# TensorE without the waits that its own earlier waits cover, in a post-norm transformer layer on 8 cores

## The edit

TensorE's program keeps, for four of its semaphores (exponentials, evictions, attention outputs, transposed outputs), the highest value that it has waited for, and leaves out a wait for that value or a lower one. For the weights of a projection only the first unit of a head pair waits. In a tile with several quarters on the diagonal only the first of them waits for the mask. The order of all other instructions is as it was. The parts that act in attention:

```diff
     def _new(self, *unit, bank=0):
         no = self.unit_no[unit] = len(self.units)
+        if unit[:2] not in {u[:2] for u in self.units}:
+            self.first_of.add(unit)
         self.units.append(unit)
...
         def tensor_program(pe):
+
+            seen_exp = seen_ev = seen_o = seen_ot = 0
+
             def project(unit, ps, first, last):
 
                 kind, a, i = unit
                 size = plan.size(unit)
                 if kind == 'K':
                     if first == 0:
-                        pe.wait_ge(sem_wk[a % 2], 16 * (a // 2 + 1))
+                        if unit in plan.first_of:
+                            pe.wait_ge(sem_wk[a % 2], 16 * (a // 2 + 1))
                         if a == 0 and i:
...
             def block_out(b):
 
+                nonlocal seen_o
                 if b == 0:
                     pe.wait_ge(sem_const, 16 * len(consts))
-                pe.wait_ge(sem_o, b + 1)
+                if b + 1 > seen_o:
+                    seen_o = b + 1
+                    pe.wait_ge(sem_o, b + 1)
...
             def scores(m):
-                if m >= 3:
+                nonlocal seen_exp, seen_ev
+                if m - 2 > seen_exp:
+                    seen_exp = m - 2
                     pe.wait_ge(sem_exp, m - 2)
-                elif m == 2:
-
+                if m == 2 and plan.nfirst > seen_ev:
+
+                    seen_ev = plan.nfirst
                     pe.wait_ge(sem_ev, plan.nfirst)
                 h = plan.tiles[m][0]
                 while h <= plan.tiles[m][-1]:
                     n = 2 if h < plan.tiles[m][-1] and plan.quarters[h + 1][:3] == (p, b, kc) else 1
                     for k in range(n):
                         for u in plan.for_scores.get(h + k, ()):
-                            pe.wait_ge(sem_ev, plan.done(*u))
+                            if plan.done(*u) > seen_ev:
+                                seen_ev = plan.done(*u)
+                                pe.wait_ge(sem_ev, plan.done(*u))
                     c, q = 128 * (h % 4), role.blocks[b][0] + 128 * qt
                     for i in range(2):
                         rows = slice(64 * i, 64 * i + 64)
                 inst.then_inc(sem_s, 1)
 
             def products(h):
+                nonlocal seen_exp, seen_ev, seen_o
                 p, b, kc, qt = plan.quarters[h]
                 m = h // 4
                 if h == 0:
                     pe.wait_ge(sem_preset, 3)
-                if h and kc == 0 and qt == 0:
-
+                if kc == 0 and qt == 0 and nblock * p + b > seen_o:
+
+                    seen_o = nblock * p + b
                     pe.wait_ge(sem_o, nblock * p + b)
                 for u in plan.for_products.get(h, ()):
-                    pe.wait_ge(sem_ev, plan.done(*u))
+                    if plan.done(*u) > seen_ev:
+                        seen_ev = plan.done(*u)
+                        pe.wait_ge(sem_ev, plan.done(*u))
                 if plan.diagonal(h):
-                    pe.wait_ge(sem_mask, plan.masked[m] + 1)
-                else:
+
+                    if not any(plan.diagonal(k) for k in range(4 * m, h)):
+                        seen_exp = max(seen_exp, m + 1)
+                        pe.wait_ge(sem_mask, plan.masked[m] + 1)
+                elif m + 1 > seen_exp:
+                    seen_exp = m + 1
                     pe.wait_ge(sem_exp, m + 1)
                 c = 128 * (h % 4)
...
                 if what == 'U':
                     no, first, last = no
                     unit, ps = plan.units[no], unit_banks[plan.bank[no]]
-                    if first == 0 and plan.before[no] is not None:
-
-                        pe.wait_ge(sem_ev, plan.before[no] + 1)
+                    if first == 0 and plan.before[no] is not None and plan.before[no] + 1 > seen_ev:
+
+                        seen_ev = plan.before[no] + 1
+                        pe.wait_ge(sem_ev, seen_ev)
```

More of the change, by code:

```diff
@@ L125, in __init__ @@
         self.unit_no = {}
+        self.first_of = set()
         self.bank = []
@@ L694, in project @@
                     if first == 0:
-                        pe.wait_ge(sem_wq[a % 2], 16 * (a // 2 + 1))
+                        if unit in plan.first_of:
+                            pe.wait_ge(sem_wq[a % 2], 16 * (a // 2 + 1))
                         if a == 0 and k + n > 512:
@@ L701, in project @@
                 else:
-                    if first == 0:
+                    if first == 0 and unit in plan.first_of:
                         pe.wait_ge(sem_wv[a % 2], 16 * (a // 2 + 1))
@@ L713, in rows_out @@
             def rows_out(unit, ps, first, last):
+                nonlocal seen_ot
                 _, qt, half = unit
-                if first == 0:
+                if unit == ('W', 0, 0):
                     pe.wait_ge(sem_wo, 16)
-                    pe.wait_ge(sem_ot, nblock * 7 + qt // 2 + 1)
+                if nblock * 7 + qt // 2 + 1 > seen_ot:
+                    seen_ot = nblock * 7 + qt // 2 + 1
+                    pe.wait_ge(sem_ot, seen_ot)
                 for hdc in range(first, last):
@@ L807, in wave @@
             def wave(w):
+                nonlocal seen_ev
                 i, q, n = plan.waves[w]
@@ L814, in wave @@
                     pe.wait_ge(sem_wgu[i % 4], 32 * (i // 4 + 1))
-                if hc == 0:
-                    pe.wait_ge(sem_ev, plan.done('T', (q + n - 1) // 128))
+                if hc == 0 and plan.done('T', (q + n - 1) // 128) > seen_ev:
+                    seen_ev = plan.done('T', (q + n - 1) // 128)
+                    pe.wait_ge(sem_ev, seen_ev)
                 if w >= 2:
```

## The computation

```python
def attention(x):
    Q = einsum('bse,hed->bhsd', x, Wq) + bq
    K = einsum('bse,hed->bhsd', x, Wk) + bk
    V = einsum('bse,hed->bhsd', x, Wv) + bv
    scores = einsum('bhsd,bhtd->bhst', Q, K) / 8
    w = softmax(where(causal, scores, -inf))
    o = einsum('bhst,bhtd->bhsd', w, V)
    return heads_side_by_side(o) @ Wo + bo

def network(x):                      # integer weights times 1/127
    return (silu(x @ wg.T) * (x @ wu.T)) @ wd.T

x = layernorm(x + attention(x))
x = layernorm(x + network(x))
```

## Where the time went without the edit

| | |
|---|---|
| median of 3 runs | 1205.96 us (1204.62 to 1266.73) |
| profiled execution, its own time | 1206.39 us |
| its span, slowest core (core 5) | 1204.8 us; cores 1191.9 to 1204.8 |
| granted TensorE clock, mean of each core | 0.997 to 0.999 |
| PE busy | 1162.6 us (96%), 11948 matmuls |
| PE weight loads busy | 702.5 us (58%) |
| ACT busy | 623.0 us (52%) |
| DVE busy | 376.6 us (31%) |
| chain that ended last | PE 94%, issue 2%, DMA 2%, DVE 1%, ACT 1% |

### Its profile

One profiled execution on the slowest core, in us unless ns is written; L12 is line 12 of the kernel. 1 busy time (PEld: TensorE's weight loads), 2 busy tenths in 40 slices (PEclk: granted clock), 3 DMA queues, 4 the chain that ended last, 5 costly groups with the idle time before them and its releaser, 6 DMA issues.

```text
span 1204.8 us, 31786 instructions; the slowest of 8 cores (1191.9 to 1204.8 us)
## 1 busy us (share of the span) xinstructions
PE 1162.6 (96%) x11948; PEld 702.5 (58%) x11948; DVE 376.6 (31%) x774; ACT 623.0 (52%) x723; POOL 88.7 (7%) x156
## 2 busy tenths in 40 slices
PE   3999999999999999999999999999999999999997
PEld 1666767766677667776666654444444445555443
DVE  0342232322323223223234566322123332222233
ACT  0028888878889888897888855311110011111100
POOL 4000000000000000000103011111110001111000
PEclk9999999999999999999999999999999999999999
DMA  8942100011000101003609675654450125554011
GB/s 107 170 80 37 20 3 2 3 37 20 2 2 2 20 2 20 3 2 72 173 7 237 131 159 94 122 83 70 78 81 36 53 70 88 88 88 71 1 52 70
DMA packets 33429, 74.05 MB, mean 61 GB/s; under 512 B 3584, under 2 KB 11776, under 8 KB 32384
## 3 DMA queue, kind: packets, MB, share of 16 engines
q0 software_dynamic: 28240, 56.11, 28.2%
q1 hardware_dynamic: 5040, 15.81, 3.6%
HBM read 112.28 MB, written 7.86 MB: 100 GB/s over the span
## 4 chain that ended last, share of the span: by engine, by line
PE 94%; issue 2%; DMA 2%; DVE 1%; ACT 1%; POOL 0%; POOLq 0%; DVEq 0%; ACTq 0%
PE bank_o L798 14%; PE ps_s L820 13%; PE ps_s L826 13%; PE ps_s L774 12%; PE ps_u L689 9%; PE ps_s L752 9%; PE ps_u L707 8%; PE ps_u L699 5%; PE ps_u L752 4%; PE ps_u L720 3%; DMA xT<-x 2%; PE ps_s L707 1%; PE ps_s L720 1%; PE ps_s L689 1%; PE bank_o L731 1%
## 5 line engine op out<-in xcount | busy, mean ns | idle before, releaser
L866 ACT ACTIVATE PT<-ps_s 128x1024 bf16<-128x1024 f32 x546 | 527.3, 1023 | 86.9 <-PE ps_s L774 79.0
L798 PEld LDWEIGHTS bank_o<-V,PT 128*128 128x128 bf16 x4368 | 185.7, 97 | 50.6 <-issue 18.7
L798 PE MATMUL bank_o<-V,PT 128*128 128x65 bf16 x4368 | 207.0, 193 | 3.1 <-ACT PT L866 1.5
L880 ACT ACTIVATE gs<-ps_s 128x512 bf16<-128x512 f32 (+1 forms) x96 | 54.8, 571 | 225.1 <-PE ps_s L820 225.0
L820 PE MATMUL ps_s<-x1T,wgb 128*128 128x512 bf16 (+1 forms) x768 | 171.2, 366 | 0.0
L826 PE MATMUL ps_s<-x1T,wub 128*128 128x512 bf16 (+1 forms) x768 | 171.2, 366 | 0.0
L774 PE MATMUL ps_s<-Q2T,K2T 64*128 64x256 bf16 (+1 forms) x2964 | 169.1, 243 | 1.4 <-ACT PT L866 1.0
L689 PE MATMUL ps_u<-xT,wk_sb 128*128 128x512 bf16 x448 | 116.3, 387 | 21.9 <-DMA xT<-x 19.7
L997 DVE TENSOR_TENSOR hT<-ps_s,gs 128x512 bf16<-128x512 f32 (+1 forms) x96 | 63.2, 658 | 232.8 <-PE ps_s L826 218.8
L774 PEld LDWEIGHTS ps_s<-Q2T,K2T 64*128 64x128 bf16 x2964 | 98.8, 94 | 41.4 <-issue 24.5
L826 PEld LDWEIGHTS ps_s<-x1T,wub 128*128 128x128 bf16 x768 | 75.1, 98 | 80.4
(11 more groups left out here) (58 smaller groups left out, 637.8 us busy)
## 6 DMA issues: line engine op xcount, KB each, us to landing
wgb<-wg POOLq DMA_DIRECT2D x48, 256.0 KB, 3.8
wub<-wu POOLq DMA_DIRECT2D x48, 256.0 KB, 4.6
xq_sb<-bo SPq DMA_DIRECT2D x15, 512.0 KB, 6.5
xq_sb<-xq POOLq DMA_DIRECT2D x15, 512.0 KB, 11.7
y<-y SPq DMA_DIRECT2D x15, 512.0 KB, 2.6
xT<-x POOLq DMA_DIRECT2D x7, 1024.0 KB, 37.2
wd_sb<-wd POOLq DMA_DIRECT2D x6, 1024.0 KB, 11.2
wk_sb<-wk POOLq DMA_DIRECT2D x8, 256.0 KB, 4.3
```

The lines of the kernel that those rows point to most:

```text
L798: inst = pe.matmul(ps_o[:, qt, k, :], PT[:, m % NSLOT, k, c:c + 128], V2[:, (p // 2) % 2, kc, 2 * (p % 2) + k, :], start=(kc == 0 and qt = ...
L866: act.activation(PT[:, no % NSLOT], ps_s[no % 3][:], AF.Exp, scale=SCALE).then_inc(sem_exp, 1)
L880: act.activation(gs[:, no % 2, 0:n], ps_s[no % 2][:, 0, 0:n], AF.Silu, scale=1.0 / 127.0).then_inc(sem_silu, 1)
```

## Timing with the edit

The kernel now needs 3.0% less time.

The change lets TensorE's program leave out each wait that one of its own earlier waits already covers. The kernel with it takes 0.970 of the time of the kernel before (95% interval 0.9672 to 0.9728), 36 us less. The median of all four of its runs, 1203.69 us, doesn't show that: two of them were disturbed by a lower TensorE clock on some cores, and such runs are left out of every ratio and range given here; the other two took 1168.99 and 1170.30 us, beside 1204.62 to 1206.95 us before.

What follows compares the result with a forecast made beforehand. The prediction took TensorE's pace in attention as the bound, with at most 79 us to gain there; its one term, 22 us for waits in the products, gave 1206 - 22 = 1184 us, range 1160 to 1207.

Steps and rivals of the forecast that it cites:

- TensorE's pace in attention sets the time: Attention, 79.8 to 696.4 us: others wait for TensorE; a shorter TensorE step saves at most ScalarE's 79 us waiting for scores.
- The removed waits are instructions of their own: Attention's products: 2,184 waits among 6,237 instructions outside the busy counts; 1,500 to 2,060 of them go.
- A satisfied wait is free while the queue is ahead: TensorE in products: no time lost while its queue is ahead; 18 of 22 weight loads take 0.62 us, 34 ns each.
- the slow tail of a run of 22 products: Attention's products: the last 4 weight loads take 0.44 us with VectorE idle, read as the sequencer being late.
- A product costs 12 ns more than in a dense run: Attention's products: 47 ns busy time against 35 ns; over 4,368 products, 52 us lost to late issue or real waits.
- the share of a half: Attention's products: a bit less than half of the 52 us, 22 us, taken as the waits' part.
- Network matmuls hide their waits: Network stage: matmuls, each over 350 ns long, hide their waits, so nothing is gained there.
- The sum of 22 us: Whole kernel: 22 us saved, all from waits in attention's products, 1206 to 1184 us.
- the larger chance, 0.53: Whole kernel: chance 0.53 of a time within 2% of before, against 0.42 faster by over 2% and 0.05 slower.
- The strongest case against: Products' lulls are real waits for evictions or instruction fetches, removed waits were free; time stays 1206 us; no separate chance given.

## Looking back

### Why the prediction was right, and where it was short

The main cause of the 36 us: a wait on a semaphore holds TensorE's sequencer, which reads its instructions and fills its queue, for 106 ns even when it is long satisfied, 126 ns with the matmuls behind it. The two matmuls that attention's products with V have between two waits take only about 64 ns (after the change 24 of them in a row took 0.76 us, 32 ns each). With a wait at each such pair the sequencer fell behind in a run of products, the queue drained, and TensorE stood still; ScalarE, and with it the chain of steps, waited for the next scores. In the trace of before 300 intervals of over 50 ns between two products end 106 or 107 ns after such a wait, and what they have over the usual 31 ns adds up to 24.2 us. With the waits for the exponentials in the products left out alone, 1,901 of them, the kernel took 0.9795 of the time of the kernel before, and the stretch from the first to the last scores, 34.9 us shorter with the whole change, was 25.3 us shorter; with them alone put back into the changed kernel, the stretch took 16 to 20 us more. The smaller part are waits at the beginning of projection units, scores and blocks.

Point by point:

- TensorE's pace in attention sets the time, and what is saved there comes off the end: right. ScalarE's idle time for scores fell by 35.8 us (79.0 to 43.2) and the stretch on the slowest core by 35.9 us. What follows the last scores changed by 0.5 us.
- The removed waits are instructions of their own, 1,500 to 2,060 of them in the products: right. 1,901 waits for exponentials left the products, and 2,547 instructions the program.
- A satisfied wait is free while the queue is ahead, and the slow tail of a run of 22 products is the sequencer being late: right, and now seen. In that tail the first matmul behind a wait starts 106 or 107 ns after the record of the wait; before it, with matmuls queued, the waits pass every 126 ns unseen. With a covered wait at every four matmuls of the products in place of every two, the intervals between products were 128.9 us, where 128.5 us was measured on the same chip without it: four matmuls of 32 ns last as long as one wait and its matmuls take to issue.
- A product costs 12 ns more than in a dense run, 52 us over all, and a bit less than half of it, 22 us, is the waits': the 22 us came close, but by luck. No row stood behind the share of a half, and the 52 us were not idle time. The intervals between the starts of successive products fell by 24.4 us and their busy time by 22.4. The other 30 us of the 52 were never idle time: the busy time of a run goes on until the last, 193 ns long matmul ends, so the mean of 42 ns that is left after the change overstates the 31 ns (126.3 us over 4,030 intervals) at which products follow each other. So of the 52 us less than half could be won in the products.
- Network matmuls hide their waits: right. With 1,896 waits added there, the time from the last scores to the end was 507.8 us, as without them.
- The sum of 22 us was 14 short of the measured 36, and the larger chance, 0.53, went to a time within 2% of before, where 3.0% was measured. What was short is a missing term: I counted only the waits within the products. All other intervals of the stretch fell by 11.5 us too. The waits for projection weights, which stand right behind the wait for the unit's bank (real at 89 of 140 units), when the queue is mostly empty, cost 3.5 to 7.1 us for 124 waits when they alone were put back into the changed kernel. Of the rest (the scores' waits for evictions and exponentials, repeated waits for outputs and masks) no run measured the parts, and they are open.

The strongest case against was that the lulls are real waits or instruction fetches and the time stays. It didn't hold: intervals over 50 ns between products went from 301 to 1, and 267 of the 301 ended at a wait for exponentials whose value had been reached at least 753 ns before. Lulls that I read as instruction fetches exist, but sum to 0.7 us of the stretch before and 0.6 after. Some waits of before, also in the tail that the prediction looked at, are followed by the next after 216 ns and not 126 (70 spacings of 210 to 222 ns in 3,339); what adds these 90 ns isn't known.

### What to carry to other kernels

A satisfied wait is not free on TensorE: here it took its sequencer 106 ns, 126 with up to eight matmuls behind it. Count waits against the streaming time of the matmuls between them, in the stretch where TensorE sets the pace. In these runs a covered wait for each 64 ns of matmuls drained the queue, one for each 128 ns cost about 2 us in all, and one for each 189 ns or more cost nothing. So hoist waits to one for each group of short matmuls, drop those that the engine's own earlier waits cover, above all the ones that follow a real wait, and leave those before long matmuls as they are.

### What the runs showed of the hardware

- The price of waits is strongly bent: 869 more waits in the products cost 1 to 2 us, 1,901 cost 16 to 20 us, and 3,965 cost 150 us (means of 730.5 and 580.3 us of the stretch, some 6 us of it the lower clock). I had expected the step from the second to the third to be 35 to 80 us.
- Matmuls and their weight loads pass the sequencer almost for nothing: two, four or eight matmuls between two waits leave the spacing at 126 ns, and sixteen at 179 to 182 ns where nothing else holds it.
- TensorE stood for 0.4 to 2.9 us at a time without a wait of its own that was open, each time until 1.0 to 1.7 us after a packet of 16,384 bytes on the instruction queue. Such lulls sum to 0.3 to 3.8 us of the stretch in the runs with up to 1,901 added waits, and explain 3.3 of the 3.6 us between two runs with the same attention code.
- The record of a wait on TensorE is 51 ns long in the trace and that of a wait on ScalarE 17; neither the 106 ns spacing nor the idle time behind it is on the page, which put the idle time down to "issue" at best.
